# Attention steps: work of the step's end moved to VectorE's idle place, normalisation spread and on ScalarE, output bias as a product, x added tile by tile

**Trace summary.** The page is one execution under the profiler, slowest core; times in us unless marked ns, Lnnn a source line. Parts: engine busy times, 40 slices in busy tenths (PEclk is TensorE's granted clock), DMA queues, the critical chain, the costliest instruction groups (busy, mean ns, idle before and its releaser), DMA issues. The chain is left out here.

```text
span 1033.2 us, 17961 instructions
## 1 busy us (share of the span) xinstructions
PE 921.4 (89%) x5601; PEld 541.1 (52%) x5601; DVE 800.5 (77%) x1866; ACT 585.8 (57%) x1342; POOL 700.8 (68%) x813
## 2 busy tenths in 40 slices
PE   6989879889999999999998966798995888969998
PEld 4646445555555555555565544344663445534555
DVE  5788898888888888888888887988888965584222
ACT  3677667667677676777676751354554453424221
POOL 3578889788888888888888871695444524545221
PEclk9999999999999999999999996888997898989999
DMA  9556555334344444444346443002000000000001
GB/s 330 156 118 138 113 86 125 67 58 79 69 78 78 77 77 77 78 77 77 76 74 154 79 79 145 4 1 67 0 0 1 1 1 0 0 21 1 21 20 41
DMA packets 180992, 70.90 MB, mean 69 GB/s; under 512 B 173330, under 2 KB 173618, under 8 KB 179891
## 3 DMA queue, kind: packets, MB, share of 16 engines
q1 hardware_dynamic: 180914, 69.96, 30.6%
HBM read 25.87 MB, written 2.11 MB: 27 GB/s over the span
## 5 line engine op out<-in xcount | busy, mean ns | idle before, releaser
L688 POOL TENSOR_TENSOR parts<-prob,parts 128x512 f16<-128x512 f32 (+3 forms) x256 | 256.4, 1020 | 10.6
L682 POOL TENSOR_SCALAR prob<-prob,sinv 128x512 f32<-128x512 f32 (+3 forms) x256 | 152.1, 594 | 76.7 <-DVE sinv L938 58.0
L771 ACT ACTIVATE prob<-prob,smin 128x512 f32<-128x512 f32 (+3 forms) x256 | 140.6, 550 | 90.4 <-DVE smin L929 90.4
L762 ACT ACTIVATE parts<-prob 128x512 f16<-128x512 f32 (+3 forms) x256 | 120.0, 469 | 54.5 <-POOL prob L682 48.1
L98 PE MATMUL bank<-hT_hi,wqk_hi 128*128 128x512 f16 x256 | 98.3, 384 | 22.1 <-DVE smin L929 19.6
L929 DVE CUSTOM_DVE_ANT_0 prob<-bank,alibi 128x512 f32<-128x512 f32 (+3 forms) x256 | 110.6, 485 | 5.3 <-POOL parts L688 2.0
L1110 PE MATMUL bank<-turned,v_hi 128*128 128x128 f16 (+3 forms) x512 | 103.0, 302 | 9.7 <-DMA turned<-parts 9.7
L864 DVE SCALAR_TENSOR_TENSOR q_lo<-bank,bcol,q_hi 128x512 f16<-128x512 f32 x64 | 48.1, 751 | 67.9 <-ACT q_hi L739 67.9
L98 PE MATMUL bank<-hT_lo,wqk_hi 128*128 128x512 f16 x256 | 98.1, 383 | 0.0
L98 PE MATMUL bank<-hT_hi,wqk_lo 128*128 128x512 f16 x256 | 98.1, 383 | 0.0
L905 DVE TENSOR_SCALAR onehot<-idx,entry,lutb 128x1072 f16<-128x1072 f16 x120 | 89.1, 783 | 0.1
(11 more groups left out here) (254 smaller groups left out, 2500.2 us busy)
## 6 DMA issues: line engine op xcount, KB each, us to landing
stage<-in_wqk SPq DMA_DIRECT2D x8, 512.0 KB, 4.8
turned<-parts SPq DMA_TRANSPOSE x256, 2.9
idx<-in_idx SPq DMA_DIRECT2D x1, 2144.0 KB, 16.0
stage<-in_wv SPq DMA_DIRECT2D x4, 512.0 KB, 5.7
stage<-in_wo SPq DMA_DIRECT2D x4, 512.0 KB, 4.3
gate<-gate_rows SPq DMA_DIRECT2D x4, 512.0 KB, 5.2
entwT<-in_entwT SPq DMA_DIRECT2D x2, 1024.0 KB, 6.7
entpw<-in_entpw SPq DMA_DIRECT2D x2, 1024.0 KB, 9.7
```

The source lines that it names most:

```text
L682: g.tensor_scalar(part, part, sinv[:, t:t + 1], PS, ALU.mult, ALU.mult).then_inc(s_norm, 1)
L688: g.tensor_tensor(prob_part(1, t), prob[:, SOFF[t]:SOFF[t] + (t + 1) * P], prob_part(0, t), ALU.subtract).then_inc(s_plo0, 1)
L762: act.activation(prob_part(0, t), prob[:, SOFF[t]:SOFF[t] + (t + 1) * P], ACT.Copy).then_inc(s_phi0, 1)
L771: act.activation(part, part, ACT.Exp, bias=smin[:, t:t + 1], scale=-1.0, accum_out=ssum[:, t:t + 1]).then_inc(s_exp, 1)
```

**Timings so far.**

| what | before |
|---|---|
| median of 3 runs | 1035.43 us |
| the profiled execution's own time | 1034.98 us |
| span of the profile | 1033.2 us |
| busy: PE / DVE / ACT / POOL | 921.4 / 800.5 / 585.8 / 700.8 us |
| mean granted TensorE clock | 0.956 |
| granted clock of the slices 40:60, 60:80, 100:120, 200:220 | 0.91 each; 1.00 in the other 20 us slices from 0 to 620 us |
| PE's waits between 40 and 615 us: for DVE smin / for the turned DMA / for DVE q_lo | 19.4 / 7.4 / 6.5 us |
| DVE's wait for ACT q_hi (L739) between 40 and 615 us | 64.6 us, 62 times |
| one DVE chunk (L407), one BATCH_NORM_STATS2 (L441), one xq tile (L455), one tq piece (L467, 128x256) | 1.42, 0.41, 0.62, 0.53 us |
| one 128x256 product: spacing of the starts in the trace | 0.11 us |
| POOL: x<-x,gob (L712) x4, x<-x,osum (L719) x8 | 2.36, 1.26 us each |

**Computes.**

```python
h = _layernorm(x, axis=-1) * (1 + ca) + sa
x = x + ga * attention(h)

def attention(x):                      # 16 heads of 128, 4 batches of 512 tokens
    q, k, v = split(x @ qkv_w + qkv_b)
    scores = q @ k.T - slope[head] * (i - j)      # causal
    ctx = softmax(scores) @ v
    return ctx @ out_w + out_b
```

**Change tried.** The weight chunks' low parts are formed right behind the second reciprocal of a step, ahead of q's low part. The statistics of batches 2 and 3 are taken one tile a step in that place (steps 12 to 15 and 28 to 31), those of batch 1 there in step 0, with the combining behind them. Scaling and modulation of batches 1 to 3 go from VectorE to ScalarE, one tile or piece a step for batches 2 and 3. The output sums of a batch are read in that same place of step 2 (not at the end of step 1) of the next one, into four tiles instead of two, and GpSimd adds them to x one tile a step. The output bias is no longer multiplied by the gate and added to x by GpSimd: its high and low float16 parts lie in two rows of a tile, and four matmuls a batch with a selecting tile add it to the output sums in PSUM. The last batch's sums are read and added by VectorE alone. Ahead of the steps, VectorE scales the first batch before it copies the modulation, and forms both of its low parts.

```diff
@@ -410,22 +415,20 @@
     def chunk_of_step(n):
         return n + EARLY if n + EARLY < len(chunks) else None
 
-    NORM_AT = {2: 1, 8: 2, 14: 3}
-    NORM_READY = {12: 1, 19: 2, 28: 3}
-
-    def norm_stats(n):
-        return NORM_AT.get(n)
-
-    def norm_scale(n):
-        return NORM_AT.get(n - 1)
+    NORM_READY = {12: 1, 28: 2, 44: 3}
+    STAT_AT = {0: (1, (0, 1, 2, 3))}
+    COMBINE_AT = {0: 1}
+    SCALE_AT = {1: (1, (0, 1)), 2: (1, (2, 3))}
+    PIECE_AT = {3 + i: (1, i) for i in range(4)}
+    for nb in (2, 3):
+        first = 16 * nb - 20
+        STAT_AT.update({first + i: (nb, (i,)) for i in range(4)})
+        COMBINE_AT[first + 4] = nb
+        SCALE_AT.update({first + 5 + i: (nb, (i,)) for i in range(4)})
+        PIECE_AT.update({first + 9 + i: (nb, i) for i in range(4)})
 
     def norm_piece(n):
-
-        if isinstance(n, int):
-            for first, b in NORM_AT.items():
-                if 0 <= n - first - 2 < 4:
-                    return b, n - first - 2
-        return None
+        return PIECE_AT.get(n)
 
     def piece_done(b, p):
         return p + 1 if b == 0 else KT + 4 * (b - 1) + p + 1
@@ -436,36 +439,50 @@
         c, half = p // 2, p % 2
         return t[:, c, b * S + half * 256:b * S + half * 256 + 256]
 
-    def ln0_statistics(v, b):
+    def ln0_statistics(v, b, tiles):
+        for t in tiles:
+            v.bn_stats(stats[:, b * TB + t, :], x[:, b * TB + t, :]).then_inc(s_nstat, 1)
+
+    def ln0_combine(v, b):
+        v.wait_ge(s_nstat, (TB + 5) * b + TB)
+        combine_stats(v, s_nstat, b, (TB + 5) * b + TB, EPS, nmean0 if b else None).then_inc(s_nvar, 1)
+
+    def ln0_inverse(g, b):
+        tiles = slice(b * TB, (b + 1) * TB)
+        g.wait_ge(s_nvar, b + 1)
+        g.tensor_tensor(rstd[:, tiles], vareps[:, tiles], mhalf[:, tiles], ALU.pow).then_inc(s_nrstd, 1)
+        if b:
+            g.wait_ge(s_nrstd, 2 * b)
+            g.tensor_tensor(nmr0[:, tiles], nmean0[:, tiles], rstd[:, tiles], ALU.mult).then_inc(s_nrstd, 1)
+
+    def ln0_scale_first(v):
+        v.wait_ge(s_nrstd, 1)
         for t in range(TB):
-            v.bn_stats(stats[:, b * TB + t, :], x[:, b * TB + t, :]).then_inc(s_nstat, 1)
-        v.wait_ge(s_nstat, (TB + 5) * b + TB)
-        combine_stats(v, s_nstat, b, (TB + 5) * b + TB, EPS).then_inc(s_nvar, 1)
-
-    def ln0_inverse(g, b):
-        g.wait_ge(s_nvar, b + 1)
-        g.tensor_tensor(rstd[:, b * TB:(b + 1) * TB], vareps[:, b * TB:(b + 1) * TB], mhalf[:, b * TB:(b + 1) * TB],
-                        ALU.pow).then_inc(s_nrstd, 1)
-
-    def ln0_scale(v, b):
-        v.wait_ge(s_nrstd, b + 1)
+            v.tensor_scalar(xq0[0][:, t, :], x[:, t, :], mean[:, t:t + 1], rstd[:, t:t + 1],
+                            ALU.subtract, ALU.mult).then_inc(s_nxq, 1)
+
+    def ln0_modulate_first(v, c):
+        v.wait_ge(s_nturn, c + 1)
+        v.tensor_scalar(tq0[0][:, c, :], bank[(3, 5)[c]][:, :], modT[:, 0, CA + c, 0:1], modT[:, 0, SA + c, 0:1],
+                        ALU.mult, ALU.add).then_inc(s_ntq, 1)
+
+    def ln0_scale(act, b, tiles):
+        act.wait_ge(s_nrstd, 2 * b + 1)
         if b > 1:
-            v.wait_ge(s_nturn, piece_done(b - 1, 3))
-        for t in range(TB):
-            v.tensor_scalar(xq0[min(b, 1)][:, t, :], x[:, b * TB + t, :], mean[:, b * TB + t:b * TB + t + 1],
-                            rstd[:, b * TB + t:b * TB + t + 1], ALU.subtract, ALU.mult).then_inc(s_nxq, 1)
-
-    def ln0_modulate(v, b, p):
-        c = p if b == 0 else p // 2
-        v.wait_ge(s_nturn, piece_done(b, p))
-        if b > 0:
-            if piece_done(b, p) > KT + 2:
-                v.wait_ge(s_nlo, piece_done(b, p) - 2)
-            src, dst = norm_bank, tq0[1 + p % 2][:, :]
-        else:
-            src, dst = bank[(3, 5)[c]][:, :], tq0[0][:, c, :]
-        v.tensor_scalar(dst, src, modT[:, 0, CA + c, b:b + 1], modT[:, 0, SA + c, b:b + 1], ALU.mult, ALU.add
-                        ).then_inc(s_ntq, 1)
+            act.wait_ge(s_nturn, piece_done(b - 1, 3))
+        for t in tiles:
+            i = b * TB + t
+            act.activation(xq0[1][:, t, :], x[:, i, :], ACT.Identity, bias=nmr0[:, i:i + 1], scale=rstd[:, i:i + 1]
+                           ).then_inc(s_nxq, 1)
+
+    def ln0_modulate(act, b, p):
+        c = p // 2
+        act.wait_ge(s_nturn, piece_done(b, p))
+        act.wait_ge(s_mread, 1)
+        if piece_done(b, p) > KT + 2:
+            act.wait_ge(s_nlo, piece_done(b, p) - 2)
+        act.activation(tq0[1 + p % 2][:, :], norm_bank, ACT.Identity, bias=modT[:, 0, SA + c, b:b + 1],
+                       scale=modT[:, 0, CA + c, b:b + 1]).then_inc(s_ntq, 1)
 
     def ln0_parts(b, p):
         if b > 0:
...
@@ -565,15 +582,15 @@
                 if n + 3 >= VALUE_UNITS:
                     values = None
                 step(n, r, b=b, m=4 * b + g - 1, next_of=next_of, ctx_h=ctx_h, out_h=out_h, values=values,
-                     boundary=opening and r == 1 and out_h is not None,
-                     bias=g == 1 and r == 3, out_first=opening and r == 2, last=False)
+                     boundary=opening and r == 2 and b > 0, bias=g == 1 and r == 2,
+                     out_first=opening and r == 2, last=False)
 
         for b in range(B):
             for g in range(4):
                 group(b, g)
         for i in range(2):
             step(NSTEP + i, i, b=B, m=None, next_of=None, ctx_h=(H - 1, None)[i], out_h=H - 2 + i, values=None,
-                 boundary=i == 1, bias=False, out_first=False, last=True)
+                 boundary=False, bias=False, out_first=False, last=True)
 
     started = s_stage + s_wmod + [s_c, s_x, s_sig, s_sil, s_whi, s_wlo, s_modp, s_mod, s_mread, s_gcol, s_gturn, s_grow,
                                   s_nstat, s_nvar, s_nrstd, s_nxq, s_nturn, s_ntq, s_nhi, s_nlo]
...
@@ -699,24 +724,16 @@
                     low(3)
                 if norm_piece(n) is not None:
                     ln0_lo(g, *norm_piece(n))
-                if norm_stats(n) is not None:
-                    ln0_inverse(g, norm_stats(n))
-                if bias:
-                    if b == 0:
-                        g.wait_ge(s_rows, 16)
-                        g.wait_ge(s_gout, 32)
-                    xb = x[:, ds(TB * b, TB), :]
-                    wait_apart(g, s_xadd, 3 * b + 1, s_passed)
-                    g.tensor_tensor(gob[:], gate[:, ds(b * D, D)], outb[:], ALU.mult).then_inc(s_gob, 1)
-                    wait_apart(g, s_gob, b + 1, s_passed)
-                    g.tensor_tensor(xb, xb, gob[:].unsqueeze(1).broadcast_to([P, TB, D]), ALU.add
-                                    ).then_inc(s_xadd, 1)
-                if boundary:
-                    wait_apart(g, s_xadd, 3 * (b - 1) + 2, s_passed)
-                    for i in range(2):
-                        wait_apart(g, s_oread, 2 * (b - 1) + i + 1, s_passed)
-                        xh = x[:, ds(TB * (b - 1) + 2 * i, 2), :]
-                        g.tensor_tensor(xh, xh, osum[:], ALU.add).then_inc(s_xadd, 1)
+                if n in COMBINE_AT:
+                    ln0_inverse(g, COMBINE_AT[n])
+                if n == 1:
+                    g.wait_ge(s_wlo, EARLY)
+                    g.memset(orow[:], 0.0).then_inc(s_pick, 1)
+                if b > 0 and 2 <= n - H * b < 2 + TB and not last:
+                    i = n - H * b - 2
+                    wait_apart(g, s_oread, 2 * (b - 1) + i // 2 + 1, s_passed)
+                    xt = x[:, TB * (b - 1) + i, :]
+                    g.tensor_tensor(xt, xt, osum[:, i, :], ALU.add).then_inc(s_xadd, 1)
             run_steps(g, step)
             for sem in started:
                 g.sem_clear(sem)
...
@@ -783,9 +800,15 @@
                 if not last:
                     prob_hi(2)
                 if norm_piece(n) is not None:
+                    ln0_modulate(act, *norm_piece(n))
                     ln0_hi(act, *norm_piece(n))
                 if not last:
                     prob_hi(3)
+                if n in SCALE_AT:
+                    ln0_scale(act, *SCALE_AT[n])
+                if n == 4:
+                    act.wait_ge(s_rows, 32)
+                    act.activation(obias[:], orow[:], ACT.Copy, scale=WS).then_inc(s_obias, 1)
                 for i in IDX_AT.get(n, ()):
                     act.wait_ge(s_idx, 16)
                     part = slice(i * IDXP, (i + 1) * IDXP)
@@ -794,7 +817,6 @@
 
         @block.vector
         def _(v):
-            v.sem_inc(s_xadd, 1)
             v.wait_ge(s_sig, 1)
             v.tensor_scalar(sig[:], sig[:], 1.0, None, ALU.add).then_inc(s_sig, 1)
...
@@ -843,14 +865,16 @@
 
             v.wait_ge(s_x, 16)
             v.wait_ge(s_const, 3)
-            ln0_statistics(v, 0)
+            ln0_statistics(v, 0, range(TB))
+            ln0_combine(v, 0)
+            ln0_scale_first(v)
             modulation(0)
-            ln0_scale(v, 0)
             chunk_lo(v, 0)
-            ln0_modulate(v, 0, 0)
-            ln0_modulate(v, 0, 1)
```

(92 more changed lines are left out.)

**Effect.** Faster: a run takes 2.2% less time than it did.

The changed kernel takes 1013.13 us, median of 4 runs (1012.59 to 1013.85), beside 1035.53 us for the kernel before in the same runs. The ratio is 0.9781, 95% interval 0.9764 to 0.9798: 22.4 us faster, where 30.9 were forecast.

A forecast was written before the change was run, and what follows sets the result against it. The prediction took VectorE's list and TensorE as nearly balanced in the 64 attention steps, with TensorE becoming the limit. Savings of 37.5 us less 6.5 us given back led to 1004.5 us, range 997 to 1015.

The forecast's parts named there:

- the 37.5 us that the forecast took off: Sum of the forecast savings: late steps 5.8 and 7.0 us, early steps 23 us, tail about 1.7 us.
- the 6.5 it gave back: Taken off the savings in all: TensorE's limit, 16 bias products at 1.8 us, steps 0 and 1, waits for turned probabilities.
- a step's end on VectorE is the critical place: Attention steps: work ending VectorE's list delays the next masking by its full length; TensorE waits 19.4 us for that.
- The early stretch: Steps 2 to 17: 164.0 us, 10.25 each, expected to fall to 141, about 8.8 each, 23 us less.
- The idle place: VectorE's idle 0.97 us in each plain step, until ScalarE has q's high part; work up to that length is free.
- The late readings: Two late steps with the output-sum reading last 11.18 us, 2.9 more than a plain one: 5.8 us saved.
- The three late bias additions: GpSimd's bias add stretches the next step's decodings and delays q's low part, about 2.3 us each: 7.0 us saved.
- A floor of about 8.4 us for TensorE: Attention steps: TensorE needs about 8.4 us a step and becomes the limit, part of the 6.5 us taken off.
- The rise of the granted clock: Four early slices at 0.91 may rise to 1.00 with fewer waits: 1 to 3 us more, left as upper edge.
- The tail: End of the attention steps: VectorE adds the last sums alone, saving about 1.7 us.

**Why the prediction was right in direction and 8.5 us too high in the gain.**

The main cause of the measured 22.4 us is that two pieces of work left the end of VectorE's list, where they delayed the next step's masking: the layer-norm statistics and scaling, and the reading of the output sums with its wait for GpSimd. With the normalisation alone put back the kernel took 1020.63 us, with the reading alone put back 1018.95, against 1013.13 changed and 1035.53 before. From the first masking to that of step 63 these two undo 8.2 and 6.8 of 20.1 us. With the bias addition back on GpSimd and the weight chunks' low parts back at the list's end, both at once, it took 1014.55 us, and its ratio to the kernel before, 0.9783, was that of the whole change, 0.9781. That the two parts add up wasn't tested, as no kernel had both back.

The measured time, 1013.13 us, lies inside the stated range of 997 to 1015 us but near its slow end. Of the 37.5 us that the forecast took off and the 6.5 it gave back, 22.4 us remained, so 15.1 were lost. The terms one by one:

- That a step's end on VectorE is the critical place was right. The steps with statistics or scaling went from 10.42 and 10.81 us (steps 14 and 15) to 8.32, and TensorE's 19.4 us of waiting for the masking vanished.
- The early stretch, steps 2 to 17, was forecast at 141 us, 8.8 for each step, and took 145.1: 19.0 us of gain instead of 23. What failed is 8.8 us for a step with a chunk: the ten of them took 9.4 each, the six behind them 8.5. The forecast let a 1.4 us chunk (the low part of a piece of weights) fill the 0.97 us in which VectorE had waited for q's high part, at a cost of the overflow of 0.4 us. But GpSimd works in that place too, and its 128x512 subtraction beside the chunk took 2.00 us instead of 1.15. ScalarE still had an index conversion of 2.07 us and a chunk's high part to do, so that in step 4 its exponent began 3.4 us behind the masking, where 0.7 is usual. In step 5 the preparation of a bias row, 1.26 us, stands in the same place on VectorE, and the forecast had nothing for it. With the chunks put back steps 4 to 6 took 8.5 us each instead of 10.21, 10.67 and 9.33, step 3 and steps 7 to 11 took 2.1 and 2.3 us more, and the whole kernel 1012.53 us. The idle place bought nothing. The Trainium skill, page "SBUF — State Buffer", section "SBUF: two separate sides", says that VectorE and GpSimd share a pair of SBUF ports as an exclusive lock, which a VectorE operation with two SBUF inputs takes against a GpSimd operation that reads SBUF. The trace agrees: the chunk's subtraction has two such inputs and ran from 71.71 to 73.23 us, and GpSimd's ended at 74.25, 1.02 us behind it.
- The late readings were forecast to give 2 x 2.9 us. Steps 33 and 49 did fall by 2.9 and 2.8 us, but the next ones rose by 0.8 each: 5.7 us gross and 4.1 net. The forecast put the reading's new place at nothing. Both halves take 1.26 us there, 0.3 more than the idle 0.97, and TensorE waited for them before it could begin the next batch's sums, by 1.36 us in step 34 and 0.5 in step 50. With the reading put back steps 34 and 50 took 8.31 us.
- The three late bias additions were forecast to give 7.0 us, and this is the largest miss. Steps 24, 40 and 56 did fall by 6.4 us in sum, but with the addition put back on GpSimd steps 18 to 62 took 393.4 us beside 393.7, no gain that can be seen, and the whole kernel took 1013.98. The four bias matmuls cost 0.63 to 0.77 us a batch, not 4 x 0.11 = 0.44; and in step 57 a wait came out that GpSimd's lateness had covered. Two loads of 1 MB for the next stage are issued in step 56, and the turned probabilities came late behind them: ScalarE waited 3.94 us for them. With the bias addition back step 57 took 8.32 us instead of 11.70; with the loads cut into sixteen pieces over sixteen steps it took 8.90, and the kernel 1009.18 us. The Trainium skill, page "DMA: Bandwidth & Descriptors", section "Issuing engines are not separate DMA queues", has all transfers run on the same 16 DMA engines. The trace agrees: the transfer issued 2.6 us behind the second load kept ScalarE waiting until 7.7 us after its issue, where 3.2 us is the median time to landing in that stretch.
- The layer-norm work of batches 2 and 3 didn't vanish, it moved from steps 8 to 19 into steps 12 to 40, which the sum left out. Step 32 rose from 8.45 to 9.49 us with only the combining of the statistics in VectorE's idle place. With the normalisation back, steps 18 to 40 took 200.0 us instead of 201.0.
- A floor of about 8.4 us for TensorE was right: plain late steps last 8.45 or 8.46 us in both kernels, but those behind a long step lasted 8.31 before and 8.45 now, probably because TensorE no longer has anything to catch up with. The 6.5 us taken off in all for what is given back were too few, and 15.1 were needed.
- The rise of the granted clock, which the forecast kept as an upper edge of 1 to 3 us more gain, did come: three of the four 20 us slices at 0.91 are at 1.00 now, and the fourth is the one around 44 us. So a part of the 22.4 us that the sum had not counted on may be in them. Its share was not measured by itself. An estimate from the rows: 4 us at a granted clock of 0.57 lose 1.7 us of full-speed work, so three such stretches are worth 5 us at most.
- The tail, forecast at 1.7 us because VectorE reads and adds the last sums alone, came at 2.1 us: 27.7 us before and 25.6 after from the start of step 63 to the next block's first VectorE row. The later stages, which the change doesn't touch, took 1.6 us more in the one profile (399.4 beside 397.8). In the kernels with one part put back or the loads cut they took 396.7 to 400.2 us, so this lies within the scatter.

**What to carry to other kernels.**

Take an idle place of one engine for free only after looking at what the other engines run in the same place: here 0.97 idle us on VectorE fell on a GpSimd subtraction that took 0.85 us longer beside a chunk. When work is moved, charge it where it goes as well as crediting where it leaves. And ask of every delay that you remove what it has been covering: the transfers issued beside it are the first to look at, and here a large load beside small urgent transfers was better cut into pieces. Before 1 or 2 us are credited to a stage from one profile, look at how much the same stage differs between kernels that leave it alone: here by 3.5 us.

**What the runs showed of the hardware.**

- Four 33-row matmuls of 256 columns that follow 128-row ones lengthen a step by 0.63 to 0.77 us, while twelve of 128 rows start 0.11 us apart. TensorE's timeline of the changed kernel, step 38:

```profile
372.38 0.27 PE L1141 MATMUL bank<-wo_hi,ctx_lo 128*128 128x256 f16 x1
372.58 0.61 PE L1148 MATMUL bank<-obias,pick 33*128 33x256 f16 x4
373.12 0.29 PE L1156 MATMUL bank<-turned,v_hi 128*128 128x128 f16 x2
```

The last full product starts at 372.38 and the first context product at 373.12: 0.74 us for five products, 0.20 of them ahead of the first small one, where 0.11 is usual. Less the 0.11 of the last full product, the four cost 0.63 us here.

- An operation on 4 columns took long beside one of GpSimd. VectorE's timeline in step 32, where the combining stands in the idle place:

```profile
318.21 0.15 DVE L343 SCALAR_TENSOR_TENSOR half_var<-stats 128x4 f32<-128x4 f32 x1
318.32 1.14 DVE L346 TENSOR_SCALAR nmean<-half_var 128x4 f32<-128x4 f32 x1
319.37 0.15 DVE L347 SCALAR_TENSOR_TENSOR half_var<-half_var 128x4 f32<-128x4 f32 x1
```

1.14 us for what took 0.17 us at the end of the list in the kernel before; GpSimd's 128x512 subtraction ran from 318.28 to 319.43 us.

- TensorE's granted clock was 0.57, 0.57 and 0.63 in stretches of 4 us behind waits of 2.94, 2.97 and 3.08 us in the kernel before, and not behind one of 3.38 us.
